# Four chained layers on one core: the first three steps of each layer norm stand in the stage in front

**Profiler page.** The page is one execution under the profiler, slowest core; times in us unless marked ns, Lnnn a source line. Parts: engine busy times, 40 slices in busy tenths (PEclk is TensorE's granted clock), DMA queues, the critical chain, the costliest instruction groups (busy, mean ns, idle before and its releaser), DMA issues.

```text
span 985.5 us, 25459 instructions
## 1 busy us (share of the span) xinstructions
PE 800.7 (81%) x8620; PEld 575.3 (58%) x8620; DVE 653.1 (66%) x1786; ACT 528.8 (54%) x1139; POOL 422.2 (43%) x648
## 2 busy tenths in 40 slices
PE   4989898987759999987996567888766679887897
PEld 1567676675437777765764335666544456665575
DVE  3788979875856777745318578888488645775520
ACT  3534534433636666664546546777645634665453
POOL 6666757654741222233437711111146812333433
PEclk8898979775967999998998969999957955999899
DMA  6811111000883557411113965564002964662034
GB/s 149 230 38 48 49 47 47 1 2 9 211 228 76 109 114 131 78 26 65 65 48 83 256 133 90 113 112 76 16 1 77 276 139 107 168 160 62 30 73 116
DMA packets 61013, 95.05 MB, mean 96 GB/s; under 512 B 10202, under 2 KB 44522, under 8 KB 56298
## 3 DMA queue, kind: packets, MB, share of 16 engines
q1 hardware_dynamic: 60906, 93.63, 39.8%
HBM read 71.48 MB, written 21.12 MB: 94 GB/s over the span
## 4 chain that ended last, share of the span: by engine, by line
PE 33%; issue 19%; DVE 14%; DMA 11%; POOL 11%; SPq 7%; ACT 4%; DVEq 1%; POOLq 0%; ACTq 0%
DVE M L1313 6%; DMA TKf<-parts_k_l 5%; PE P L1799 5%; PE P L1719 5%; PE P L1791 4%; PE P L1638 4%; DMA parts_q_l<-Q3f 3%; PE P L1665 3%; PE P L1613 3%; SPq L475 2%; DMA TQf<-MT 2%; POOL KBLK L669 2%; SPq L459 2%; DVE XH L1274 2%; PE P L1694 2%
## 5 line engine op out<-in xcount | busy, mean ns | idle before, releaser
L1313 DVE TENSOR_REDUCE M<-P 128x4 f32<-128x512 f32 x320 | 208.4, 686 | 93.4 <-PE P L1638 90.5
L980 ACT ACTIVATE PROB<-P 128x512 f32<-128x512 f32 x320 | 182.0, 593 | 57.3 <-PE P L1665 54.7
L768 POOL COPY HID<-VALL 128x144 f32<-128x144 f32 (+3 forms) x96 | 30.0, 315 | 316.1 <-PE P L1719 315.9
L1638 PE MATMUL P<-TKf,TQf 49*128 49x128 bf16 (+2 forms) x1280 | 85.1, 236 | 33.7 <-DVE M L1313 19.0
L926 ACT ACTIVATE XM<-P,V 128x128 f32<-128x128 f32 x192 | 76.4, 455 | 42.2 <-PE P L1569 42.0
L1719 PE MATMUL P<-PROB,HID 128*32 128x128 f32 x2560 | 95.0, 287 | 0.0
L1638 PEld LDWEIGHTS P<-TKf,TQf 49*128 49x128 bf16 (+2 forms) x1280 | 59.3, 104 | 58.6 <-DVE M L1313 26.6
L1665 PE MATMUL P<-TQf,TKf 51*128 51x128 bf16 (+2 forms) x1280 | 81.7, 227 | 11.5 <-DMA TQf<-MT 8.6
L1799 PEld LDWEIGHTS P<-W,HID 128*128 128x128 f32 x512 | 64.8, 191 | 29.0 <-issue 17.5
L1569 PE MATMUL P<-ident,XH 128*128 128x128 f32 x192 | 38.2, 333 | 52.3 <-DVE XH L1274 52.3
L1045 ACT ACTIVATE HID<-P,C 128x512 f32<-128x512 f32 x64 | 44.0, 687 | 59.4 <-PE P L1791 59.4
(11 more groups left out here) (199 smaller groups left out, 1817.0 us busy)
## 6 DMA issues: line engine op xcount, KB each, us to landing
PROB<-gate_rows SPq DMA_DIRECT2D x32, 256.0 KB, 4.2
parts_q_l<-Q3f SPq DMA_DIRECT2D x32, 192.0 KB, 3.6
parts_k_l<-K3f SPq DMA_DIRECT2D x32, 192.0 KB, 3.8
TQf<-parts_q_l SPq DMA_DIRECT2D x32, 192.0 KB
TKf<-parts_k_l SPq DMA_DIRECT2D x32, 192.0 KB
XM<-gate_rows SPq DMA_DIRECT2D x24, 256.0 KB, 5.0
TQf<-parts_q_l SPq DMA_DIRECT2D x40, 128.0 KB
TKf<-parts_k_l SPq DMA_DIRECT2D x40, 128.0 KB
```

The costliest lines, as they stand in the source:

```text
L980: act.activation(PROB[:, r, l.first[j]:l.first[j] + 4, :].rearrange("p h q -> p (h q)"), bank(2 + j % 2), ACT.Exp).then_inc(ex, 1)
L1313: dve.tensor_reduce(M[:, r, l.first[j]:l.first[j] + 4], bank(qk_bank(l, st, j)).rearrange("p (h k) -> p h k", h=4), AX.X, ALU.max, negate= ...
L1638: last = pe.matmul(bank(qk_bank(l, st, j), 128 * i, 128 * i + 128), TQ[lo:lo + l.extra, r, h % 8, tok], TK[lo:lo + l.extra, r, h % 8, tok] ...
```

**Old kernel.**

- median of 3 runs: 984.92 us (974.04 to 987.11)
- the profiled execution: 987.29 us, span 985.5 us
- granted TensorE clock, mean: 0.88
- busy: TensorE products, VectorE: 800.7 us (81%), 653.1 us (66%)
- busy: ScalarE, GpSimd: 528.8 us (54%), 422.2 us (43%)

**Task.**

```python
def reference(x, cond_1024, mask_BxSxSx11_ik0, ...):   # x: 32 x 128 x 128, float32
    x = _L0_cond_ref(x, cond, adj, ...)   # graph attention, 16 heads, 20 keys, two directions
    x = _L1_cond_ref(x, cond, ...)        # 16 heads, causal, then an MLP of 4 x 128
    x = _L2_cond_ref(x, cond, ..., 16)    # 16 heads, then a norm instead of an MLP
    x = _L3_cond_ref(x, cond, ...)        # 8 heads, then an MLP of 4 x 128
    return x

# layer 1; layer 3 has the same form
mod = silu(condition) @ Wada + bada
sh_a, sc_a, gt_a, sh_m, sc_m, gt_m = split(mod, 6, axis=1)
xm = _layernorm(x, g1, be1) * (1.0 + sc_a[:, None, :]) + sh_a[:, None, :]
x = x + gt_a[:, None, :] * _attention(xm, Wqkv, Wproj, bproj)
xm = _layernorm(x, g2, be2) * (1.0 + sc_m[:, None, :]) + sh_m[:, None, :]
x = x + gt_m[:, None, :] * (gelu(xm @ W1 + b1) @ W2 + b2)

# layer 2
h1 = _attention(_sln(hidden, w, ...)) @ Wp.T + bp + hidden
return _sln(h1, w, ...) + h1
```

**Patch.** The loop over steps gets a first step, and each norm's stage begins at step 3. Steps 0 to 2 are issued among the last steps of the stage in front: behind samples 1 to 3 of the last round of layer 0, behind steps B+1, B+3 and B+5 of an attention, and behind steps 8 to 10 of the MLP and the norm. The out-bias products and the turned gate rows move into layer 0, at groups 6 and 7 and behind them, in one PSUM bank; nine stores of gate rows become one. Waits for whole stages become waits for the banks or buffers that are used.

```diff
-def run_steps(eng, step, n, last, first, unroll, rounds):
-
-    for s in range(first):
+def run_steps(eng, step, n, last, first, unroll, rounds, begin=0):
+
+    for s in range(begin, first):
         step(Step(n, s))
...
+        HEAD = 3
+        GATE_STEPS = [(NG - 1, 0), (NG, 0), (NG, 1)]
+        def head_in_graph(g, j):
+            return Step(NG, j - 1) if isinstance(g, int) and g == NG and 1 <= j <= HEAD else None
+        def head_in_attention(st):
+            return Step(NG, (st.fixed - B) // 2) if st.fixed in (B + 1, B + 3, B + 5) else None
+        def head_in_groups(st):
+            return Step(NG, st.fixed - NG) if st.fixed is not None and NG <= st.fixed < NG + HEAD else None
...
-                for i in range(9):
-                    sp.dma_start(gate_dram[i], ROWS[:, i, :]).then_inc(gdw, 16)
-                sp.wait_ge(gdw, 16 * 9)
+                sp.dma_start(gate_dram.rearrange("i b f -> b i f"), ROWS).then_inc(gdw, 16)
+                sp.wait_ge(gdw, 16)
...
+                    if head_in_attention(st):
+                        ln_rstd(LN_OF[l.n] + 1, head_in_attention(st))
...
+                if head_in_graph(g, j):
+                    act.wait_ge(s_modv, MODV_END)
+                    modulate(0, head_in_graph(g, j))
...
+                    if head_in_attention(st):
+                        modulate(u + 1, head_in_attention(st))
...
+                if isinstance(g, int) and g == NG - 2 and j == 0:
+                    out_biases()
+                if head_in_graph(g, j):
+                    ln_rows(0, head_in_graph(g, j))
...
+                    if u in (1, 5) and st.fixed is not None and st.fixed - G_ROWS < 2:
+                        dve.wait_ge(wg, B * (u // 4) + B - GB * (1 - st.fixed + G_ROWS))
...
                 def group_tail(st):
                     ln_rows(um, st)
+                    if l.n < 2 and head_in_groups(st):
+                        ln_rows(um + 1, head_in_groups(st))
...
+            def ln_turn(u, st):
+                if not st.on(G_TURN):
+                    return
+                g, r = st.item(G_TURN), st.mod(G_TURN, 2)
+                n = NG * u + g
+                pe.wait_ge(xh, GB * (n + 1))
+                if st.past(G_TURN + 2) or u in (2, 4):
+                    pe.wait_ge(xm, GB * (n - 1))
+                elif u == 0:
+                    pe.wait_ge(v0c, 3 * NG)
+                    pe.wait_ge(obc, 3)
+                    pe.wait_ge(q0c, 2 * NG)
+                else:
+                    pe.wait_ge(mx, S2_BASE[u // 2] + LAYERS[u // 2].banks * B)
+                for j in range(GB):
+                    last = pe.transpose(bank(r, S * j, S * j + S), XH[:, r, j, :], ident[:, :])
+                last.then_inc(xt, 1)
...
+            def gate_rows(i):
+                pe.wait_ge(obv, 4)
+                if i < 2:
+                    pe.wait_ge(v0c, 3 * (NG - 1 + i))
+                else:
+                    pe.wait_ge(obc, 2)
+                names = (("gt1", "gt4", "gb1", "gb3"), ("gb4", "gt2", "gt5", "gb2"), ("gb5",))[i]
+                for k, name in enumerate(names):
+                    last = pe.transpose(P[0:B, 0, D * k:D * k + D], V[:, VI[name], :], ident[:, :])
+                last.then_inc(obr, 1)
...
-                run_steps(pe, project_pe, NG, NG + G_MAIN, 4 if l.n else 6, 2, 2 if l.n else 1)
+                run_steps(pe, project_pe, NG, NG + G_MAIN, 6, 2, 1, HEAD)
...
                     out_product()
                     product_v()
+                    if head_in_attention(st):
+                        ln_turn(u + 1, head_in_attention(st))
...
-                pe.wait_ge(xadd, B * (l.n + 1))
                 pe.wait_ge(ex, S2_BASE[l.n] + l.banks * B)
+                pe.wait_ge(o4c, B * (l.n + 1))
+                pe.wait_ge(nrm, B * (l.n + 1))
...
-                run_steps(pe, mlp_pe, NG, NG + G_MAIN, 4 if li else 6, 2, 2 if li else 1)
-                pe.wait_ge(xg, NG * (1 if l.n == 0 else 3))
+                    if l.n == 0 and head_in_groups(st):
+                        ln_turn(um + 1, head_in_groups(st))
+
+                run_steps(pe, mlp_pe, NG, NG + G_MAIN, 4 if li else 6, 2, 2 if li else 1, HEAD)
+                pe.wait_ge(ge, 4 * NG * (li + 1))
+                pe.wait_ge(yg, NG * (li + 1))
```

More of the change, by code:

```diff
@@ L650, in _, with ln_rstd @@
             pool.wait_ge(s_set, 15)
+            def ln_rstd(u, st):
+                if not st.on(0):
+                    return
+                g, r = st.item(0), st.mod(0, 2)
+                pool.wait_ge(agg, GB * (NG * u + g + 1))
+                pool.tensor_tensor(VE[:, r, :], MV[:, r, :, 1], eps[:, 0 if u < 4 else 1, :], ALU.add).then_inc(ve, 1)
+                pool.wait_ge(ve, NG * u + g + 1)
+                pool.tensor_tensor(RSTD[:, r, :], VE[:, r, :], minus_half[:, :], ALU.pow).then_inc(rs, 1)
             def adj_product(g, i):
@@ L702, in graph_pool @@
                     add_branches(*ago(g, j, 4))
+                if head_in_graph(g, j):
+                    ln_rstd(0, head_in_graph(g, j))
             for i in range(3):
@@ L713, in _ @@
             pool.memset(VALL[:, :].rearrange("p (n c) -> p n c", c=9)[:, :, 8:9], 1.0).then_inc(ones_v, 1)
[L715 to L722, removed]
             for l in LAYERS:
@@ L746, in _ @@
                         .then_inc(ones_v, 1)
-                run_steps(pool, project_pool, NG, NG + G_MAIN, 4, 2, 2)
+                run_steps(pool, project_pool, NG, NG + G_MAIN, 4, 2, 2, HEAD)
                 if stop == "p1":
@@ L790, in _ @@
                 if l.n == 1:
-                    run_steps(pool, lambda st: ln_rstd(um, st), NG, NG, 4, 2, 2)
+                    run_steps(pool, lambda st: ln_rstd(um, st), NG, NG, 4, 2, 2, HEAD)
+                    for i in range(HEAD):
+                        ln_rstd(um + 1, Step(NG, i))
                 def mlp_pool(st):
-                    ln_rstd(um, st)
+                    if st.fixed != G_TURN:
+                        ln_rstd(um, st)
                     li = l.n // 2
@@ L807, in mlp_pool @@
                         pool.tensor_tensor(xs, xs, GATES[:, 4 + r, :], ALU.add).then_inc(xg, 1)
+                    if l.n == 0 and head_in_groups(st):
+                        ln_rstd(um + 1, head_in_groups(st))
                 if l.gated:
-                    run_steps(pool, mlp_pool, NG, NG + G_TAIL, 4, 2, 2)
+                    run_steps(pool, mlp_pool, NG, NG + G_TAIL, 4, 2, 2, G_TURN)
                 if stop in (l.name + "m", l.name + "f"):
@@ L822, in _, with modulate, copy_gate_rows @@
             act.wait_ge(s_cs, 1)
+            def modulate(u, st, parts=range(GB)):
+                if not st.on(G_TURN):
+                    return
+                g, r = st.item(G_TURN), st.mod(G_TURN, 2)
+                if 0 in parts:
+                    act.wait_ge(xt, NG * u + g + 1)
+                    if u % 2 and st.fixed is not None and st.fixed - G_TURN < 2:
+                        act.wait_ge(xb, B * (u // 2) + B - GB * (1 - st.fixed + G_TURN))
+                    if st.past(G_TURN + 2):
+                        who, base = XM_USED[u]
+                        act.wait_ge(who, base + (g - 1) * XM_RISE[u])
+                for j in parts:
+                    b = GB * g + j
+                    act.activation(XM[:, r, S * j:S * j + S], bank(r, S * j, S * j + S), ACT.Identity,
+                                   bias=V[:, VI["c" + LN[u][0]], bass.ds(b, 1)],
+                                   scale=V[:, VI["a" + LN[u][0]], bass.ds(b, 1)]).then_inc(xm, 1)
+            XM_USED = {0: (vp, 0), 1: (up, 0), 2: (vp, NG), 3: (ygt, 0), 4: (vp, 2 * NG), 5: (up, 4 * NG)}
+            XM_RISE = {0: 1, 1: 4, 2: 1, 3: 1, 4: 1, 5: 4}
+            def copy_gate_rows(i):
+                n = (4, 4, 1)[i]
+                act.wait_ge(obr, i + 1)
+                act.activation(ROWS[:, 4 * i:4 * i + n, :].rearrange("p i f -> p (i f)"), P[0:B, 0, 0:n * D],
+                               ACT.Copy).then_inc(obc, 1)
             def adj_float(g, i):
@@ L898, in graph_act @@
                     copy_q(g + 1, 1 - p, j - 2)
+                if isinstance(g, int) and (g, j) in GATE_STEPS:
+                    copy_gate_rows(GATE_STEPS.index((g, j)))
+                if head_in_graph(g, j):
+                    act.wait_ge(s_modv, MODV_END)
+                    modulate(0, head_in_graph(g, j))
             act.wait_ge(s_set, 15)
@@ L911, in _ @@
                 return
[L913 to L934, removed]
             act.activation(w("l3_q"), w("l3_q"), ACT.Copy, scale=0.25).then_inc(w3s, 1)
-            XM_USED = {0: (vp, 0), 1: (up, 0), 2: (vp, NG), 3: (ygt, 0), 4: (vp, 2 * NG), 5: (up, 4 * NG)}
-            XM_RISE = {0: 1, 1: 4, 2: 1, 3: 1, 4: 1, 5: 4}
-            act.wait_ge(s_modv, MODV_END)
             for l in LAYERS:
@@ L966, in project_act @@
                     act.activation(K3[:, r, 1, :], R1[:, 1, :], ACT.Copy).then_inc(spk2, 1)
```

(99 more changed lines are left out.)

**Predicted.** Latency between stages, not an engine, was taken as the bound: five gaps shrink by 34.4 us, less 4 us of delay, plus 1 us for the clock, so 31 us off the path and 953 us, range 942 to 967.

**Outcome.** The edit saved 3.0% of the run time.

| | before | after |
|---|---|---|
| median | 984.21 us (974.04 to 987.11) | 952.38 us (950.2 to 965.25) |
| ratio of the times | 1 | 0.9701, 95% interval 0.9665 to 0.9737 |
| span of the profiled execution | 985.5 us | 949.2 us |
| busy: TensorE products, VectorE | 800.7, 653.1 us | 780.4, 652.1 us |
| busy: ScalarE, GpSimd | 528.8, 422.2 us | 528.3, 422.1 us |

The kernel became 3% faster. The ratio compares mean times and leaves out the one execution of 965.25 us, which was in a slower state, so it is not the quotient of the medians. VectorE, ScalarE and GpSimd are busy for the same time as before: the change moved work and removed none.

A forecast was written before the change was run, and what follows sets the result against it.

The forecast's parts named there:

- five gaps that shrink by 34.4 us: Idle TensorE time between stages, around layer norms: 7.6 + 6.9 + 6.9 + 5.5 + 7.5 = 34.4 us would go.
- 4 us of delay: Stages taking up moved work: it delays the last steps it stands among; an estimated 4 us taken back.
- 1 us for a higher clock: First up products of two MLPs no longer start at a low clock: about 0.7 us each, 1 us credited.
- last addition of layer 0 to first query product: Gap behind layer 0, 7.6 us: about nothing would be left of it.
- layer 1, last score product to first MLP product: Gap from layer 1's last attention addition to its first MLP product, 6.9 us: about nothing would be left.
- last down product of layer 1 to layer 2's first product: Gap before layer 2, 7.8 us: about 2.3 us would remain, as the first turn stays; 5.5 us gained.
- layer 2, last score product to layer 3's first product: Gap from layer 2's attention end to layer 3's first query product, 31.6 us: 7.5 us gained.
- layer 3, last score product to first MLP product: Gap between layer 3's attention end and MLP, put at layer 1's 6.9 us: about nothing would be left.
- the rows moved out of layer 3's head: They land in layer 2 where VectorE is already full; its own work, some 24 us, remains of 31.6 us.
- The way to the other side: Transfer-paced stages give the head start back: some 12 us remain, 973 us; chance of within 2%, 0.16.

**Why the prediction was right.**

The main cause: the first three steps of each norm no longer run while TensorE waits for them. With all of them put back behind their stages, and the rest of the change kept, the kernel took 983.66 us, 0.9998 of the time before (interval 0.9956 to 1.004); with them in place it took 952.38 us, 0.9701 of the time before (0.9665 to 0.9737).

- The forecast was 953 us: five gaps that shrink by 34.4 us, less 4 us of delay, plus 1 us for a higher clock. 952.38 us was measured. The sum by boundary, from the two profiles (the rows that start at a score product hold the delay of the attention's last steps, the forecast column does not):

| boundary | before, us | after, us | shorter by | forecast |
|---|---|---|---|---|
| last addition of layer 0 to first query product | 7.58 | 0.90 | 6.7 | 7.6 |
| layer 1, last score product to first MLP product | 15.15 | 10.50 | 4.7 | 6.9 |
| last down product of layer 1 to layer 2's first product | 7.64 | 2.03 | 5.6 | 5.5 |
| layer 2, last score product to layer 3's first product | 40.04 | 32.70 | 7.3 | 7.5 |
| layer 3, last score product to first MLP product | 13.16 | 9.84 | 3.3 | 6.9 |
| sum | | | 27.6 | 34.4 |

- The gaps themselves, from each stage's last addition or last down product, shrank by 6.7, 6.4, 5.6, 8.8 and 5.9 us, 33.4 us for the 34.4 forecast. That of layer 3's MLP, put at 6.9 us by its likeness to layer 1's, was 6.9 us. Of the 6.7 us behind layer 0, 0.7 come from lifting the gate rows out, as that gap is 6.9 us with all moved steps put back.
- That the rows moved out of layer 3's head land in a stretch which VectorE fills, so that only part of that gap goes, held: 31.6 us became 22.8 between attention and projection, and VectorE was busy for 22.5 of the 22.8.
- Two corrections to the sum were mis-sized. The delay of the stage that takes the moved work up was put at 4 us; the last additions of the three attentions came 1.7, 1.4 and 2.6 us later after their last score products, 5.8 us unrounded. On VectorE the moved statistics and scalings stand ahead of the last addition: in layer 1 the product that it takes up had ended at 442.04 us, and it started at 443.55, behind the scalings. And 1 us was credited for products that would no longer start at a low clock, read from the up products of layer 1; there it did not come. The first four MLP products of layer 1 took 2.89 us before and 3.42 us after, at a mean granted clock of 0.65 (454.06 to 457.00 us) and 0.53 (444.36 to 447.80 us): after the change the clock was full up to the boundary (1.00 from 439.00 to 444.36 us, TensorE busy for 2.93 of these 5.36 us) and fell at the first products all the same. The gain came at one boundary of the five: the first two products of layer 2 took 1.91 us before, at a granted clock of 0.50, and 1.13 us after, at 1.00. At the other three the clock of the first products was 0.50 before and 0.50 to 0.58 after.
- With the boundaries as measured the sum is 27.6 us against a forecast of 31. The measured ratio is a gain of 25.9 to 33.0 us, so it holds both and can't tell them apart; that the median came within 1 us of the forecast is partly luck.
- The way to the other side, that paced stages would give the head start back, did not happen. With the steps of layer 0 put back alone the kernel took 958.23 us, 5.9 us more, and the projection behind it ended 4.9 us later. With only the attentions' steps in place it took 970.05 us, 12.7 us less than the 982.72 us of the kernel before on the same chip. With those of the MLP and the norm put back alone it took 964.5 us, 12.1 us more.
- The profiled pair differs by 36.3 us, more than the medians. Some 10 us of it lie in layer 3's attention (115.2 and 105.3 us to the last score product), where TensorE was held at 1.2 GHz for longer before. This does not follow the change: over eight profiles the stage took 105 to 115 us, whether or not the attentions hold moved steps. With them in place it took 105.3 us, and 105.6, 107.4 and 112.4 us where other steps were put back; without them it took 115.2 and 108.2 us in two executions of the kernel before, 104.9 us with all steps put back and 114.8 us with the attentions' put back. The three longest went with a longer stretch at 0.50.
- Open: the three kinds put back one at a time (layer 0's steps, the attentions', those of the MLP and the norm) lost 5.9, 19.8 and 12.1 us by the medians, together more than the 31.3 us of all at once. By the ratios to the kernel before, which ran beside each of them, the losses are 4.7, 15.6 and 11.6 us, 32.0 in all for 29.2 us of all at once; the intervals are too wide to tell these from each other. The middle one, the attentions, rests on four executions from 966.81 to 979.55 us, of which the slowest had the long stretch at the low clock; the 12.7 us of the attentions alone fit the profiles better, where the boundaries of the three attentions (layer 2's counted to the first product of its norm) shrink by 12.9 us. How often each length of that stretch occurs was not measured, nor whether the moved steps bring as much without the narrower waits. Nor was it separated how much of the gain beyond the 27.6 us comes from the clock: single executions had a mean granted clock of 0.898 to 0.921 after the change and of 0.884 to 0.904 with all moved steps put back.

**What to carry to other kernels.**

When stages of a program that runs in order follow one another, read the time between the last product of one and the first of the next, and ask which steps of the next need only data that has long been there; issued among the last steps of the stage in front they can run in its idle time. Charge for the engine that takes them: what is put ahead of that stage's last instruction delays it, here by 1.4 to 2.6 us at each attention. Where one engine fills the stage that takes the steps up, less is gained: from the first product of layer 2's norm to layer 3's first product 22.3 us pass for 24.7, with VectorE busy for 22.5 of the 22.8 us around them. And a closed gap is a gain only if the stage behind does not give it back: the narrower waits alone closed 5.9 us of idle time ahead of layer 2's scores, and with them, but without the moved steps, the kernel took 983.66 us for 982.71 of the kernel before beside it.

**What was not expected of the hardware.**

The same program held TensorE at 1.2 GHz in layer 3's attention for one 15 us window and part of the next in one execution, and for three windows and part of a fourth in another, with TensorE busy for 14.8 and 14.7 us in the middle two. The stage took 108.2 and 115.2 us, a difference of 7 us, over a fifth of what the change brought. What decides the length stays open. The Trainium skill, page "TensorE: Matmul & The Clock Gate", section "Part 1: The HAM clock gate", says that the number of matmuls that run at the low clock at the start of one and the same kernel is "run-variable". The Trainium skill speaks there of the start of a kernel; these traces show a stage inside one program that varies between executions, with 108.2 and 115.2 us. So a difference inside a stretch that the change doesn't touch is to be looked for in a second profile of the kernel before, ahead of being explained.
